# Work at the seams between three stages of a fused kernel: VectorE pools the first rows, engines share the semaphore set-up

**Trace summary.** How to read it: one execution, slowest core, us unless ns; L and a number is a source line. 1 busy time by engine, 2 the same in 40 slices (tenths; PEclk the granted TensorE clock), 3 DMA queues, 4 the chain that set the end, 5 groups by cost and what they waited for, 6 DMA issues and landing times.

```text
span 1799.0 us, 35087 instructions
## 1 busy us (share of the span) xinstructions
PE 1566.9 (87%) x13496; PEld 1253.2 (70%) x13496; DVE 982.6 (55%) x2976; ACT 825.4 (46%) x2353; POOL 195.3 (11%) x319
## 2 busy tenths in 40 slices
PE   4898899686996986987788989999999999999886
PEld 3676667445855856657666668888888889988555
DVE  5679676378788787688663324444444442223102
ACT  2453454274664754655243324445454444344221
POOL 2222120100100101001210110111010100000000
PEclk8999999897997997988799759999999997899557
DMA  7000000000000000000000000000000000000000
GB/s 194 1 1 1 1 1 1 1 2 2 2 2 2 2 2 2 2 2 2 1 1 1 1 0 1 4 4 1 7 1 7 1 7 1 7 1 7 1 7 6
DMA packets 12072, 13.02 MB, mean 7 GB/s; under 512 B 1713, under 2 KB 10705, under 8 KB 11345
## 3 DMA queue, kind: packets, MB, share of 16 engines
q1 hardware_dynamic: 11904, 10.77, 2.2%
HBM read 8.67 MB, written 2.10 MB: 6 GB/s over the span
## 4 chain that ended last, share of the span: by engine, by line
issue 45%; POOL 3%; POOLq 2%; PE 1%; DVE 0%; DVEq 0%
POOL att_big L747 1%; POOL r_root_p L957 0%; POOL r_root_a L957 0%; POOL r_root_r L957 0%; POOLq L956 0%; POOL r_root_z L957 0%; POOLq L738 0%; POOLq L730 0%; PE r_up L1095 0%; PE r_down L1147 0%; POOL r_roots L949 0%; POOLq L734 0%; POOLq L948 0%; POOLq L736 0%; POOLq L732 0%
## 5 line engine op out<-in xcount | busy, mean ns | idle before, releaser
L1297 ACT ACTIVATE r_state<-r_scan 32x4 f32<-32x4 f32 x1024 | 170.8, 167 | 450.7 <-PE r_scan L1003 434.1
L1003 PEld LDWEIGHTS r_scan<-r_state,r_wideA 128*128 128x128 f32 x1522 | 248.6, 196 | 69.7 <-ACT r_state L1297 14.9
L1003 PE MATMUL r_scan<-r_state,r_wideA 128*128 128x4 f32 x1522 | 240.0, 228 | 7.9 <-ACT r_state L1297 7.8
L1496 DVE SCALAR_TENSOR_TENSOR x_all<-r_down,r_weight,x_all 128x128 f32<-128x128 f32 x256 | 72.0, 344 | 249.1 <-PE r_down L1120 249.1
L1120 PE MATMUL r_down<-moe,r_hT 128*128 128x128 f32 x1024 | 195.9, 310 | 0.0
L1095 PE MATMUL r_up<-r_x2T,moe 128*128 128x256 f32 x512 | 159.6, 420 | 5.3 <-ACT r_hT L1369 5.3
L2250 DVE TENSOR_TENSOR att_big<-at_ring,att_big 128x512 f16<-128x512 f32 x192 | 124.1, 685 | 46.1 <-ACT att_big L1902 45.4
L1120 PEld LDWEIGHTS r_down<-moe,r_hT 128*128 128x128 f32 x1024 | 147.4, 201 | 2.2
L331 PEld LDWEIGHTS f_down<-moe,f_hT 128*128 128x128 f32 x1024 | 126.2, 195 | 31.3 <-issue 25.8
L1902 ACT ACTIVATE att_big<-at_ring 128x512 f16<-128x512 f32 x192 | 111.5, 596 | 65.5 <-PE at_ring L2053 63.4
L331 PE MATMUL f_down<-moe,f_hT 128*128 128x128 f32 x1024 | 127.7, 279 | 3.5 <-ACT f_hT L218 3.5
(11 more groups left out here) (340 smaller groups left out, 3119.6 us busy)
## 6 DMA issues: line engine op xcount, KB each, us to landing
x_all<-in_x SPq DMA_DIRECT2D x8, 256.0 KB, 7.9
moe<-in_moe SPq DMA_DIRECT2D x2, 1024.0 KB, 10.7
out<-x_all SPq DMA_DIRECT2D x8, 256.0 KB, 2.3
att_big<-in_att_wq SPq DMA_DIRECT2D x1, 512.0 KB, 7.0
att_big<-in_att_wk SPq DMA_DIRECT2D x1, 512.0 KB, 9.0
att_big<-in_att_wv SPq DMA_DIRECT2D x1, 512.0 KB, 11.0
att_big<-in_att_wo SPq DMA_DIRECT2D x1, 512.0 KB, 11.1
bin<-in_bin SPq DMA_DIRECT2D x2, 256.0 KB, 4.2
```

Of the source, the lines that this page charges most:

```text
L1003: nc.tensor.matmul(at(to, t), weights[:, :], last, start=False, stop=(t == 127), skip_group_check=True).then_inc(s_step, 1)
L1297: nc.scalar.activation(at(state[b][0:STATE, :]), at(scan[b][0:STATE, :]), ACT.Tanh).then_inc(s_tanh, 1)
```

**Starting point.**

| what | value |
| --- | --- |
| median time of 3 runs | 1800.66 us |
| time of the profiled execution | 1800.76 us |
| its span in the trace | 1799.0 us |
| TensorE matmuls busy | 1566.9 us (87%) |
| VectorE busy | 982.6 us (55%) |
| ScalarE busy | 825.4 us (46%) |
| GpSimd busy | 195.3 us (11%) |
| memset of att_values on VectorE, in the first block | 5.18 us |
| GpSimd idle ahead of its first work in stage 2 | 43.65 us |
| granted TensorE clock, 560 to 580 us | 0.72 |

**Reference program.**

```python
# stage 1
x = x + 0.5 * _L0_ffn_ref(_layernorm(x, axis=-1), ...)   # attention over the 4 sequences, 8 experts, top 2
# stage 2: 16 heads, blocks of 16 rows, a fine level and 5 coarse levels
x = x + _L0_attn_ref(_layernorm(x, axis=-1), ...)
# stage 3
x = x + 0.5 * _L0_ffn_ref(_layernorm(x, axis=-1), ...)
x = x + 0.5 * _L1_ffn_ref(_layernorm(x, axis=-1), ...)   # binarised MLP
x = x + _L1_attn_ref(_layernorm(x, axis=-1), ...)        # recurrence over 1,024 steps, MLP
x = x + 0.5 * _L1_ffn_ref(_layernorm(x, axis=-1), ...)
```

```python
for _ in range(num_levels):
    q = q.reshape(q.shape[0], -1, 2, DIM_HEAD).mean(2)
    k = k.reshape(k.shape[0], -1, 2, DIM_HEAD).mean(2)
    v = v.reshape(v.shape[0], -1, 2, DIM_HEAD).sum(2)
    qkvs.append((q, k, v))
```

**Change tried.**

- VectorE's memset of the values' tile goes to GpSimd, at the end of stage 1.
- SyncE no longer waits for the first loads (columns, identity, weights) at the end of the first block; ScalarE and TensorE wait for them at their first use.
- For the first entry of stage 2, VectorE instead of GpSimd adds up the five coarse levels of xT; GpSimd adds only the bias.
- In the first entry, ScalarE's fine high keys wait for the turned rows only, and its first coarse level waits for the coarse sums; in later entries the fine high keys still wait for both. In every entry TensorE's first products wait for the fine low keys alone, and those of the coarse rows for all low keys.
- The 45 semaphores of stage 3 are raised by five engines, nine each, instead of by SyncE alone.

```diff
@@ stage 1, GpSimd
                 a2(GROUPS - 1)
+                pool.memset(att["values"][:, :, :, :], 0.0)
@@ stage 1, ScalarE
                 def a_ln1T(g):
-
+                    if g == 0:
+                        act.wait_ge(*S["first_loaded"])
@@ stage 1, TensorE
                 def p_turn1(g):
 
+                    if g == 0:
+                        pe.wait_ge(*S["first_loaded"])
@@ block ahead of stage 3
             @block.sync
             def _(sp):
-                for s in sems:
+                for s in sems[0::5]:
                     sp.sem_inc(s, ONE)
+
+            @block.gpsimd
+            def _(pool):
+                for s in sems[1::5]:
+                    pool.sem_inc(s, ONE)
...
+            @block.vector
+            def _(dve):
+                for s in sems[4::5]:
+                    dve.sem_inc(s, ONE)
@@ stage 2, GpSimd
                     last.then_inc(s_pool, 1)
+                    add_bias(s)
+
+                def add_bias(s):
                     pool.tensor_tensor(xs(s), xs(s), S["att_bias"][:, :, :].broadcast_to([128, GROUPS, D]),
                                        ALU.add).then_inc(s_bias, 1)
 
                 scales(0)
-                pool_levels(0)
+                pool.wait_ge(s_xT, ONE + 1)
+                add_bias(0)
@@ stage 2, ScalarE
                 def hi_keys(s, l):
+                    if l == (1 if s == 0 else 0):
+                        act.wait_ge(s_pool, ONE + s + 1)
                     if l == 0:
-                        act.wait_ge(s_pool, ONE + s + 1)
-
+                        act.wait_ge(s_xT, ONE + s + 1)
@@ stage 2, TensorE
                     if n == 0:
+                        pe.wait_ge(s_kfine, ONE + s + 1)
+                    if n == 2 * HEADS:
                         pe.wait_ge(s_klo, ONE + s + 1)
@@ stage 2, VectorE
+                def first_levels():
+
+                    dve.wait_ge(s_xT, ONE + 1)
+                    for l in range(1, LEVELS + 1):
+                        v = xT[:, COL0[l - 1]:COL0[l - 1] + COLS[l - 1]].rearrange("p (t o) -> p t o", o=2)
+                        last = dve.tensor_tensor(xT[:, COL0[l]:COL0[l] + COLS[l]], v[:, :, 0], v[:, :, 1], ALU.add)
+                        if l < LEVELS:
+                            dve.drain()
+                    last.then_inc(s_pool, 1)
+
                 def lo_keys(s, l):
...
-                        dve.tensor_tensor(keys[:, 0:FINE, 2, :], fine, keys[:, 0:FINE, 0, :], ALU.subtract)
+                        dve.tensor_tensor(keys[:, 0:FINE, 2, :], fine, keys[:, 0:FINE, 0, :],
+                                          ALU.subtract).then_inc(s_kfine, 1)
...
                 norm(0)
+                first_levels()
                 for l in range(LEVELS + 1):
                     lo_keys(0, l)
@@ first block
                 load_all(sp, products, S["att_w_loaded"])
-                sp.wait_ge(s_first, 16 * len(first))
 
             @block.vector
             def _(dve):
-                if True:
-                    dve.memset(att["values"][:, :, :, :], 0.0)
```

More of the change, by code:

```diff
@@ L929, in _ @@
             def _(sp):
-                for s in sems:
+                for s in sems[0::5]:
                     sp.sem_inc(s, ONE)
+            @block.gpsimd
+            def _(pool):
+                for s in sems[1::5]:
+                    pool.sem_inc(s, ONE)
+            @block.scalar
+            def _(act):
+                for s in sems[2::5]:
+                    act.sem_inc(s, ONE)
+            @block.tensor
+            def _(pe):
+                for s in sems[3::5]:
+                    pe.sem_inc(s, ONE)
+            @block.vector
+            def _(dve):
+                for s in sems[4::5]:
+                    dve.sem_inc(s, ONE)
         with nc.Block() as block:
@@ L1764, in hierarchical_attention @@
         s_xT, s_pool, s_khi, s_klo, s_keys = sem("rows_out"), sem("pooled"), sem("keys_hi"), sem("keys_lo"), sem("keys")
+        s_kfine = sem("keys_lo_fine")
         s_xm, s_xhi, s_xlo = sem("xm"), sem("xm_hi"), sem("xm_lo")
@@ L2492, in macaron_kernel @@
         S["others_loaded"] = s_others, 16 * len(others)
+        S["first_loaded"] = s_first, 16 * len(first)
         att_ctx = ctx.enter_context(ExitStack())
```

**Effect.** Run time went up by 1.5%.

The changed kernel takes 1825.87 us (median of 6 runs, 1825.26 to 1832.29) against 1801.33 us before (6 runs): 1.0148 times, interval 1.013 to 1.0166, so 24.5 us slower. On the chip of the first experiments the kernel before itself spread from 1781.9 to 1830.3 us, so no verdict rests on the times taken there, and what is argued from their traces goes up to 1390 us only, ahead of the stretches in which they part.

A forecast was written before the change was run, and what follows sets the result against it. Three short stretches where TensorE stands still and all engines wait for one chain were taken as the limit; 0.6 + 2.2 + 1.7 = 4.5 us saved gave 1796.2 us, between 1793.3 and 1798.8.

The forecast's parts named there:

- lands in its idle time: End of stage 1: the values' memset, moved to GpSimd, falls where GpSimd is idle; no cost was put on it.
- a shorter chain at a seam reaches the end almost whole: Three stretches where TensorE stands still: time cut from the chain all engines wait for stays saved; 4.5 us in sum.
- The start: First barrier: without VectorE's long memset it opens near 7.0 instead of 7.64 us, giving 0.6 us.
- The attention's first entry: Stage 2's entry: VectorE's levels, about 1.8 to 2.1 us, run beside ScalarE's fine keys; 2.2 us saved.
- that contention: Attention's entry: GpSimd's bias addition beside VectorE's levels may slow them; 0.4 us taken off, leaving 2.2.
- forecast start of the key copy: Attention's entry: ScalarE's copy of the keys starts near 358.0 instead of 360.80 us, called about 2.6 us sooner.
- Raising the semaphores from five engines: Entry of the last stage: 45 SyncE increments of 55 ns become nine per engine; 1.7 us saved.
- a moved clock: After the lone early product, TensorE has another 20 us at granted 0.72: up to 5.6 us back, near 1804; slower 0.04.

The follow-up runs named there:

- first experiments: Four partial kernels: memset back on VectorE, rest kept; against the kernel before, memset alone moved, VectorE filled by extra memsets, late first block: 1829.0, 1811.4, 1840.0, 1836.0 us.
- late start: The kernel before with extra VectorE memsets in the first block, so all work comes later, without a stall in stage 1: 1810.45 us, 1.005 times.

**Why the prediction was wrong.**

The prediction was 1796.2 us, faster by 4.5, between 1793.3 and 1798.8; the kernel takes 1825.87 us, slower by 24.5.

**The memset on GpSimd "lands in its idle time": the step that failed.** The prediction put this edit's cost at nothing. GpSimd was idle, but VectorE was not. One normalisation instruction of 0.34 us took 9.48 us and ended 0.08 us after the 10.34 us memset. TensorE waited 7.68 us for it and ran at half clock to 315 us. Against the same instructions before, the kernel was 1.0 us ahead at the start of stage 1's experts and 9.1 us late at their end. The memset moved alone makes the kernel slower by 9.9 us (1811.31 against 1801.42 us, interval of the ratio 1.0035 to 1.0068), so this is the cause of about 10 of the 24.5 us. The Trainium skill, in "SBUF — State Buffer", section "Who interferes with whom", states that VectorE's `tensor_scalar` can run in a mode that uses a port pair shared with GpSimd, and that whoever issues first holds the pair for its whole instruction. The trace agrees: the memset was issued at 301.18 us, the normalisation at 302.12, and it took 9.48 us. The instruction group just ahead of it, which reads one of its two tiles from TensorE's result bank, kept its 1.13 us.

**That a shorter chain at a seam reaches the end almost whole, as nothing is tied to absolute time: wrong.** With the memset back on VectorE and all other edits kept, the two later seams each gain 1.0 us and lose 0.9 to 1.0 us of it again within their stage. At the first of them, the attention's entry, TensorE's clock rises at 368.0 us, in the kernel before at 366.5: that is as much later as the whole kernel ran late ahead of the seam, so the sooner products spend 0.6 of the 1.0 us at half clock; where the rest goes was not followed. At the last stage's entry the clock rises at 897.0 instead of 895.6 us, and 0.5 of the 1.0 us is gone there.

**The terms of the sum.** The start was to give 0.6 us: the barrier does open 0.65 us sooner, but the wait put ahead of ScalarE's first activation puts its 1.28 us table load behind TensorE's first result, and that activation comes 0.71 us later than before. With the memset alone moved, without that wait, it came 0.70 us sooner, so the late load costs 1.4 us. With the memset back, where the barrier opens no sooner, the first expert activation is 1.4 us late. In the whole change it is 1.0 us early all the same: its instructions were still 0.7 us late at 44.7 us and 0.8 early at 47.0, with a granted clock of 0.70 from 36 to 46 us where it was 0.52 before. That gain goes with the clock and not with the barrier, and the prediction had no such term. The attention's first entry was to give 2.2 us and gave 1.17: the five additions take VectorE 4.11 us, not about 2, as the second, of 256 columns, took 2.41 us and ended 0.29 us after GpSimd's 2.85 us bias addition beside it. That it waited for GpSimd is read from this, and no run tried it apart. The prediction had named that contention and allowed 0.4 us. (Its forecast start of the key copy, 358.0 against 360.80, is 2.8 us sooner and not the 2.6 it goes on with, a slip of 0.2 us.) Raising the semaphores from five engines was to give 1.7 us and gave 1.07: VectorE's idle time ahead of the last stage fell from 3.31 to 2.24 us, so the 55 ns the prediction put on each increment do not account for it.

**The other 13 to 15 us were foreseen in kind only.** The prediction's way to a slower kernel was a moved clock, up to 5.6 us and 1804 us in all. Read at the same instructions, the changed kernel is 9.9 us late at 1388 us and 23.1 us late at the end: one stretch at half clock of before, near 1503 to 1544 us, does not come (16.2 us gained), and the last one begins near 1612 instead of 1664 us, with TensorE busy 58.4 and 58.9 of 60 us in the two stretches from 1500 to 1620 us (about 31 us lost). How busy TensorE was does not tell the two apart: with the memset back it was busy 58.2 and 59.1 of 60 us in the same two, and its last long stretch began only near 1651. The loss repeats: 1825.87 and 1825.27 us in two sets of executions. It is not the stall's doing alone (with the memset alone moved the kernel is 14.8 us late both at 1388 us and at the end of its trace), nor a late start's (8.5 and 8.4), nor that of the other edits alone, which make the kernel faster by 13.1 us (1788.31 us) by the stretches after 1388 us only. The parts would sum to 9.9 - 13.1 = -3.2 us; together they give +24.5. Why both together bring the long last stretch stays open: no kernel had the memset and only some of the other edits, and on another chip a kernel with nothing but a late start was at half clock from 1629 to 1799 us too.

**Main cause.** The memset on GpSimd turns the change from faster to slower: with it put back on VectorE and every other edit kept, the kernel takes 1788.31 us instead of about 1825.5. About 10 of the 24.5 us are VectorE's stall behind it, shown by that edit alone. The rest is TensorE's half clock after 1500 us, shown in the granted clock (about 185 us of it up to 1800 us instead of 154, and some 12 us more to the end at 1822 us), with its trigger not settled. The 13.1 us that the other edits gain without the memset are luck of the same clock and come from no seam.

**What to carry to other kernels.**

Before work goes to an idle engine, look at what the engine beside it does in that stretch: a long GpSimd instruction can hold a short VectorE one for as long as it lasts (here 10.34 us held one of 0.34 us for 9.48). A wait moved to its first use can move a table load behind it too (here from 8.06 to 16.27 us), and a gain at a seam has to be followed past the next change of TensorE's clock before it is counted. In a kernel whose clock falls in the middle of dense work (here to 0.50 with TensorE busy for 60 of 60 us), compare the same instruction's start in both traces, section by section: here a total that was 13 us better (the memset back) came from no seam.

**What the runs showed that was not expected.**

- The kernel before, at the same instructions to 0.1 us in two traces where its times are steady, took 1781.9 to 1830.3 us on another chip. It was not traced there. The kernel with the memset back was traced on two chips: at 1388 us it was 1.4 and 1.1 us late, at 1483 us 1.4 and 28.3.
- GpSimd's memset was issued as 12,288 f16 elements and took 10.34 us; VectorE's of the same tile as 6,144 words, in 5.18 us; that is 0.84 ns an element in both. The Trainium skill, in "VectorE: DVE Perf Modes", section "Zero memsets can be issued as uint32 (trn2)", says that a memset's time goes by elements and not by bytes, and that VectorE's memsets of zero can be issued four bytes at a time. VectorE's row agrees, and GpSimd's has the same time per element.
- The barrier ahead of the attention held VectorE 1.25 us in the changed kernel, and 0.84 before. It is 1.25 with the memset put back as well, and 0.84 with the memset alone moved, so it comes from the other edits; no run here tells which.
